# A recommendation tower's first and last pair: comparisons and table splits in another order, unit copies shared between two engines

## The diff under test

In the first pair VectorE's list takes one comparison and one split in turn; the two comparisons for the next pair and the copies of half of each unit are placed ahead of most weight splits. ScalarE copies the other half of each unit, and does five of seven high parts of the weights after the unit copies. The buffers `inter_l`, `inter_h` and `inter`, which lie over the staging buffers, are in another order in memory, so the clearing of `inter` waits for eight splits instead of ten. In the last pair ScalarE copies the last two transposes of tile B before the second unit, and VectorE's first score of the pair before stands behind the splits.

```diff
-        inter = sb("inter", [P, SLOT, WIDE])
-        inter_h = sb("inter_h", [P, SLOT, WIDE], fp32r)
-        inter_l = sb("inter_l", [P, SLOT, WIDE], fp32r)
+        inter_l = sb("inter_l", [P, SLOT, WIDE], fp32r)
+        inter_h = sb("inter_h", [P, SLOT, WIDE], fp32r)
+        inter = sb("inter", [P, SLOT, WIDE])
...
# ScalarE, last_pair
-                unit(1, g)
                 copy_tile(1, 3, g)
                 copy_tile(1, 4, g)
+                unit(1, g)
                 layer1_act(3, g - 1)
...
# ScalarE, first pair
-            act.wait_ge(table_split, SMALL)
+            act.wait_ge(table_split, 8)
             nc.scalar.copy(inter[:, :, :]..., zero...).then_inc(inter_zero, 1)
             copy_small(8, 0)
             copy_tile(0, 4, 0)
             act.wait_ge(sides_in, 16)
-            for j in range(5):
-                high_weights(j)
-            act.wait_ge(inter_zero, 1)
+            high_weights(0)
+            high_weights(1)
             copy_tile(1, 0, 0)
-            unit(0, 0, range(QUADS))
+            unit(0, 0)
             copy_tile(1, 1, 0)
             copy_tile(1, 2, 0)
+            unit(1, 0)
+            copy_tile(1, 3, 0)
             split_high(0, 0)
-            unit(1, 0, range(QUADS))
             split_high(1, 0)
-            high_weights(5)
-            copy_tile(1, 3, 0)
-            high_weights(6)
             copy_tile(1, 4, 0)
+            for j in range(2, SLOT):
+                high_weights(j)
...
# VectorE, last_pair
                 split_low(0, g)
-                score(0, g - 1)
                 unit(3, g, (0, 1))
                 split_low(1, g)
                 split_low(2, g)
                 split_low(3, g)
+                score(0, g - 1)
                 score(1, g - 1)
...
# VectorE, first pair
-            dve.sem_inc(unit_out_dve, 2 + UNITS // 2)
+            dve.sem_inc(unit_out_dve, 2)
...
             compare(0, 0)
             compare(1, 0)
             split_table(0)
             split_table(1)
-            split_table(2)
-            compare(2, 0)
-            compare(3, 0)
-            split_table(3)
-            compare(4, 0)
-            split_table(4)
-            split_table(5)
-            compare(5, 0)
-            split_table(6)
-            split_table(7)
-            compare(6, 0)
-            split_table(8)
-            compare(7, 0)
-            split_table(9)
-            compare(8, 0)
-            compare(9, 0)
+            for k in range(2, SMALL):
+                compare(k, 0)
+                split_table(k)
             compare(0, 1)
+            compare(1, 1)
+            unit(0, 0)
             split_weights(0)
             split_weights(1)
-            split_weights(2)
-            compare(1, 1)
-            split_weights(3)
-            split_weights(4)
+            unit(1, 0)
+            compare(2, 1)
             split_low(0, 0)
-            compare(2, 1)
             split_low(1, 0)
-            split_weights(5)
+            for j in range(2, 5):
+                split_weights(j)
             compare(3, 1)
-            split_weights(6)
+            for j in range(5, SLOT):
+                split_weights(j)
```

## The computation

```python
e = jnp.stack([tbl_0[ids[:, 0]], ..., tbl_26[ids[:, 26]]], axis=1)   # 2048 x 27 x 128
z = jnp.einsum('bnd,bmd->bnm', e, e)[:, i, j]                        # i, j = triu_indices(27, k=1)
h = jnp.concatenate([z.reshape(2048, -1), dense_ctx], axis=1)        # 2048 x 367
h = jnp.maximum(h @ W_top1 + b_top1, 0.0)                            # 367 x 512
h = jnp.maximum(h @ W_top2 + b_top2, 0.0)                            # 512 x 256
y = h @ W_top3                                                       # 256 x 1
```

## Where the time went without the edit

| what | before |
|---|---|
| time, median of 3 runs | 390.77 us (387.81 to 390.92) |
| the profiled execution's own time | 386.76 us |
| its span | 384.7 us |
| TensorE matmul busy | 341.3 us (89%) |
| VectorE busy | 289.0 us (75%) |
| ScalarE busy | 192.7 us (50%) |
| GpSimd busy | 266.0 us (69%) |
| TensorE waiting for one-hot matrices | 20.2 us, 5 times |
| one comparison of 8 chunks, of 10 chunks | 2.28 us, 2.83 us |
| end of the second comparison for pair 1, made in the first pair | 56.6 us |

### Profiler output for the unedited kernel

How to read it: one execution, slowest core, us unless ns; L and a number is a source line. 1 busy time by engine, 2 the same in 40 slices (tenths; PEclk the granted TensorE clock), 3 DMA queues, 4 the chain that set the end, 5 groups by cost and what they waited for, 6 DMA issues and landing times.

```text
span 384.7 us, 14630 instructions
## 1 busy us (share of the span) xinstructions
PE 341.3 (89%) x6288; PEld 321.0 (83%) x6288; DVE 289.0 (75%) x369; ACT 192.7 (50%) x524; POOL 266.0 (69%) x281
## 2 busy tenths in 40 slices
PE   0687576999999999999999999999999999889977
PEld 0686566899889988999889988999889988789866
DVE  4498985877698679878798679868797779883571
ACT  2345369652467327742566426832555335822751
POOL 6877777777777777777777777777777777773000
PEclk9968998999999999999999999999999999999999
DMA  5989346343433332343333341343334342321000
GB/s 176 258 268 337 88 132 162 76 100 81 94 75 78 92 99 57 82 95 91 85 76 81 92 100 53 80 99 92 79 75 88 90 91 62 76 69 36 5 3 1
DMA packets 24233, 37.23 MB, mean 97 GB/s; under 512 B 6672, under 2 KB 17552, under 8 KB 24208
## 3 DMA queue, kind: packets, MB, share of 16 engines
q0 software_dynamic: 8704, 17.84, 19.5%
q1 hardware_dynamic: 15360, 18.92, 18.4%
q10 hardware_dynamic: 144, 0.12, 0.1%
HBM read 36.85 MB, written 0.01 MB: 96 GB/s over the span
## 4 chain that ended last, share of the span: by engine, by line
PE 72%; DVE 6%; ACT 3%; issue 2%; ACTq 0%; DVEq 0%
PE ps_t L252 33%; PE ps_g L277 12%; PE ps_h L295 12%; PE ps_t L267 6%; PE ps_h L308 6%; DVE onehot L575 5%; PE ps_t L295 1%; ACT inter L138 1%; PE ps_g L308 1%; ACT emb L418 1%; DVE inter L138 1%; ACT inter_h L434 0%; ACT w_sb L450 0%; ACT emb L411 0%; DVE hid L614 0%
## 5 line engine op out<-in xcount | busy, mean ns | idle before, releaser
L233 POOL DMA_INDIRECT rows<-tbl,ids_sb x272 | 265.1, 975 | 84.0 <-issue 80.2
L575 DVE TENSOR_TENSOR onehot<-ids_wide,ps_rows 128x2048 fp32r<-128x2048 int32 (+1 forms) x80 | 189.9, 2391 | 35.3 <-PE ps_t L252 30.9
L252 PE MATMUL ps_t<-onehot,table_h 128*128 128x256 f32 x672 | 102.6, 298 | 26.4 <-DVE onehot L575 20.2
L252 PEld LDWEIGHTS ps_t<-onehot,table_h 128*128 128x128 f32 x672 | 88.7, 197 | 30.4 <-issue 14.5
L138 ACT COPY inter<-ps_g 27x112 f32<-27x112 f32 x328 | 78.9, 241 | 40.5 <-PE ps_g L277 37.0
L252 PE MATMUL ps_t<-onehot,table_l 128*128 128x256 f32 x672 | 96.6, 289 | 0.0
L252 PEld LDWEIGHTS ps_t<-onehot,table_l 128*128 128x128 f32 x672 | 89.5, 198 | 0.0
L138 DVE COPY inter<-ps_g 27x112 f32<-27x112 f32 (+1 forms) x184 | 48.0, 261 | 26.5 <-PE ps_g L277 24.5
L277 PE MATMUL ps_g<-emb 128*27 128x27 f32 x4096 | 53.0, 193 | 11.3 <-ACT emb L418 6.6
L277 PEld LDWEIGHTS ps_g<-emb 128*27 128x27 f32 x4096 | 44.3, 104 | 22.1 <-issue 17.3
L411 ACT COPY emb<-ps_t 128x512 f32<-128x512 f32 x33 | 27.6, 837 | 69.0 <-PE ps_t L252 68.9
(11 more groups left out here) (31 smaller groups left out, 95.0 us busy)
## 6 DMA issues: line engine op xcount, KB each, us to landing
ids_wide<-ids_small SPq DMA_DIRECT2D x80, 128.0 KB, 3.3
rows<-tbl,ids_sb POOLq DMA_INDIRECT x272, 2.7
stage<-small SPq DMA_DIRECT2D x8, 512.0 KB, 10.1
stage<-small SPq DMA_DIRECT2D x2, 640.0 KB, 6.8
hid<-w SPq DMA_DIRECT2D x5, 256.0 KB, 7.2
w_sb<-w SPq DMA_DIRECT2D x2, 256.0 KB, 7.8
w_sb<-w SPq DMA_DIRECT2D x1, 512.0 KB
inter<-dense_ctx SPq DMA_DIRECT2D x8, 32.0 KB
```

The costliest lines, as they stand in the source:

```text
L233: nc.gpsimd.indirect_dma_start(rows[:, s, i, :], None, large_tables[i], bass.IndirectOffsetOnAxis(ap=ids_sb[:, t * LARGE + i:t * LARGE + i ...
L252: last = nc.tensor.matmul(to, part[:, CHUNK_AT[k] + c, :], onehot[:, k % 2, c, :], start=(c == 0 and part is table_h), stop=(c == TABLE_CH ...
L575: nc.vector.tensor_tensor(onehot[:, k % 2, 0:n, :], ids_wide[:, k % IDS, :].unsqueeze(1).to_broadcast([P, n, WIDE]), ps_rows[:, first:firs ...
```

## Timing with the edit

The kernel now needs 0.6% less time.

| what | before | after |
|---|---|---|
| time, median of 20 runs each | 390.32 us (386.74 to 392.90) | 388.78 us (384.50 to 391.85) |
| ratio after to before | | 0.994 (95% interval 0.9913 to 0.9968) |
| the profiled execution's own time | 386.76 us | 389.95 us |
| its span | 384.7 us | 388.0 us |
| TensorE matmul busy | 341.3 us | 342.7 us |

By the medians the kernel became 1.5 us (0.4%) faster. All ratios in this document leave out executions more than 1.5% above the fastest of their kernel, here seven of 20 after and one of 20 before; the means of all 20 differ by 1.2 us (0.3%), so the gain is small however it is taken. The two traces alone say the opposite by 3.3 us, because the profiled execution of before was among the fastest of its kernel and that of after was slower than its median; so the traces are read here for where the time goes, and the medians for how much.

What follows compares the result with a forecast made beforehand. TensorE was taken to set the pace in the steady pairs, held by VectorE at the start; 7 us kept from the earlier start and about 1.3 us in the last pair made about 8 us less: 382.8 us, range 379.0 to 387.0.

Steps and rivals of the forecast that it cites:

- VectorE's new order saves its wait for the third table: First pair: comparison runs inside VectorE's 4.65 us wait; last split ends near 44.5 us, next pair's second comparison near 49.
- Units copied by two engines: End of first pair: half of each unit copied on VectorE, so the look-up comes at about 52 us instead of 59.7.
- Some is paid back in the second pair: Second pair: later weight splits and ids behind the second layer's load take back part of the lead; 7 us stay.
- The strongest way to slower: Second pair: late splits and ids hold VectorE, TensorE stands 10 us or more, time 395 us; slower had chance 0.03.
- The gathers cap the gain at about 7 us: Last pair: last gather issued at 349.91 us, 2.6 us to landing; at most about 7 us of earlier start arrives.
- The last pair saves 1.3 us: Last pair: unit three's 0.67 us delay goes, moved score takes 0.9 us out of a 2.08 us wait; about 1.3 us.

## Afterwards

### Why the prediction was wrong

The forecast was 382.8 us (379.0 to 387.0), 8 us less than before; measured were 388.78 us against 390.32, a gain of 1.5 us. The main cause: the change freed five loads of ids to go out in a burst with the second layer's weights, and that burst held back the blocks in which TensorE's own instructions are fetched. TensorE stood still for 5.07 us in the middle of the first pair's fourth unit of dot products (3.42 us in a second trace of the same kernel), in a place where the kernel before runs through. With nothing but these loads set in two groups, the changed kernel took 382.66 us, 0.981 of the kernel before, and the stop was 0.43 us. The reverse says the same: the kernel before, with these loads held until the first pair's last transposes are done, got a stop of 2.82 us and took 395.12 us, 5.1 us more.

Point by point:

- *VectorE's new order saves its wait for the third table; the first pair's last split ends near 44.5 us, the second comparison for the next pair near 49.* Right: 43.8 and 48.2 us.
- *Units copied by two engines bring the look-up of 59.7 us to about 52 us.* Right: 51.54 us, and TensorE entered the loop over the middle pairs at 57.42 instead of 67.54 us. That TensorE's granted clock would no longer fall to 0.50 in the first 36 us was not forecast.
- *Some is paid back in the second pair, 7 us should stay.* This is the step that failed. At the first-layer matmuls in the second pair's list 0.15 us stayed in one trace of the kernel after and 2.36 us in the other, both against one trace of before that was 3.6 us faster than that kernel's median. In the first, 2.27 and 5.07 us went into the stops in the third and fourth unit, and the rest of the 10 us mostly into matmuls at half pace around them (the granted clock was 0.81 from 60 to 69 us and 0.55 from 69 to 72). With the loads in two groups 7.5 us stayed at this place (70.51 against 77.97 us), so what the forecast said of the engines' waits held; it had followed what each engine waits for by semaphores, and in these stops TensorE waits for none.
- *The strongest way to slower: late weight splits and the ids behind the second layer's load hold VectorE, and TensorE stands for 10 us or more.* It named the right loads and the wrong victim. The ids were early enough (VectorE waited for ids once, 4.5 us at the very start, and 4.1 us there in the kernel before); their packets were in the way of TensorE's instructions. It had 3% and the time of 395 us; by the medians the cost was smaller than the lead, so the kernel did not become slower.
- *The gathers cap the gain at about 7 us.* Not reached: even with the loads in two groups the last transposes came at 355.61 us, 6.4 us after the last gather was issued at 349.24.
- *The last pair saves 1.3 us.* Mis-sized: two waits shrank as forecast (0.67 to nothing, 2.08 to 1.14 us), but from the last transposes of tile A to the pair's own first-layer matmuls it took 19.62 and 19.41 us in two traces, 19.54 before. In the last pair's units the traced kernel stopped four times for instructions (0.20, 0.46, 0.57 and 0.41 us) where the kernel before had one such stop of 0.19 us; between 110 and 326 us neither kernel fetched a block for TensorE, but the last pair has instructions of its own. With the loads in two groups it took 18.96 us.

How the loads hold the instructions back was narrowed by what they carry. With 16 columns of each of these loads (nearly no bytes, all packets) the stop was 2.53 us and the time 384.24 us; with 8 of 128 partitions (few packets too) there was no stop and the time was 381.99 us. The time from the end of the third unit's stop to the start of the next block's packet tells the same: 7.28 and 6.06 us in the two traces with all loads whole, 5.97 with only the second layer's weights cut to 16 columns, 4.79 with all six loads cut so, 2.56 with the loads in two groups, and 1.52 with 8 of 128 partitions of all six. So packets of next to no bytes hold a block back; bytes seem to count as well, from one or two traces each. By what mechanism a queue's packets hold back the blocks of another was not found out.

In the Trainium skill, the page "Runtime: NRT & Kernel Launch", section "Instruction fetch mechanics", says that TensorE's instruction memory is refilled in blocks of 16 KiB, 256 instructions each, over a DMA queue that the sequencer drives itself. The trace agrees: 18 packets with 0.29 MB in all, about 16 KB each, and from the first stop to the second TensorE has 25 + 16 + 85 matmuls, each with its weight load, that is 252 instructions. The same section calls the cost of passing from block to block mostly hidden; here the measurement differs, with 2.27 and 5.07 us in the open.

Left open: the stop of 1.9 to 2.4 us in the third unit is in every trace that has the changed first pair. SyncE's last weight and bias loads (issued from 51.3 to 54.1 us) are before it in the same way, but no run moved them, so that cause is only argued; that TensorE, freed of its old waits, simply arrives before its next block is not excluded there. A stop of 0.9 to 1.5 us in the second pair's first unit (1.51 us at 102.26) is in every trace of the changed kernel, also with few packets and with the loads in two groups, and in the kernel before with its loads held, but not in the kernel before as it was; no run was made on it. Both traces of the changed kernel also show a look-up at half pace at the start of the last pair (2.07 us for 8 matmuls and 1.76 to 1.79 for the next 8, against 1.21 and 1.12 before): the granted clock was 0.50 there, from 339.0 to 342.4 us in the one trace and from 336.7 to 340.1 in the other, while with the loads in two groups it was not (1.22 us). Why it fell there was not tested.

### What to carry to other kernels

When a change lets an engine reach new code earlier, or lets a queue issue loads earlier, look at both on one time axis: a burst of loads at the moment when an engine runs many short instructions for the first time can stop it where no semaphore is waited for (here for 5.07 us). A wait that spreads loads out can be worth keeping even when the data could come sooner: one wait put between the loads brought the kernel from 388.78 to 382.66 us. In the profile such a stop is idle time "from issue" in the middle of a run of equal instructions, with the DMA view's row of kind "instruction" missing until some 2.3 us before it ends.

### What the runs showed of the hardware that was not expected

- A load of few bytes can stand in the way nearly like a large one: while 553 packets with 0.03 MB in 5 us used 5.8% of the DMA engines, no instruction block came and the gathers moved 0.13 MB; with 96 packets and 0.07 MB the block came and the gathers moved 0.26 MB in the same 5 us.
- Dot products of 128 x 27 by 27 use instructions up quickly: a unit of 128 matmuls with its weight loads is 256 instructions, one block, and takes 1.3 to 2.2 us when nothing stops it, while a block in the last pair's units came only every 3.3 to 4.4 us.
- A stop costs more than its length: after 5.07 us of standing still, 8 matmuls took 2.08 us instead of 1.21, at a granted clock of 0.55 from 69 to 72 us, which is close to the lower of its two levels (1.2 of 2.4 GHz).
